# Two layers on eight cores: the order of work up to the first scan, and six of eight gate chunks in the first half

## What was changed

Up to the first scan: TensorE begins with 32 filler matmuls rather than 14 and drops the two behind the modulation columns; ScalarE modulates ahead of the exponential of A's log, and normalises two of the four late chunks that GpSimd normalised; the late half of the input projection runs as one block after the first block of dt's low rank; B and C follow all of that low rank; ScalarE evacuates dt's low rank of the first half ahead of the last two convolution blocks, and C ahead of the second half's softplus rather than among the decays. Among the scans: the eight gate chunks start at tiles 20, 25, 30, 50, 55, 60, 66 and 71 rather than 20, 24, 28, 32, 66, 70, 74 and 78, and VectorE reads each two tiles later rather than in the tile; the late transposes of u move from tiles 40 to 52 to 34 to 46. The skip term clears its bank with its first matmul rather than with one of its own. Some later tiles of the out-projection and the residual shift by one to six.

```diff
--- before.py
+++ after.py
@@ -50,13 +50,13 @@
 SKIP = 3, 6, 9, 12
 LATE_C = 14
 GATES = 17
-EARLY_GATE = 20, 24, 28, 32
-LATE_U = 40, 44, 48, 52
-LATE_GATE = 66, 70, 74, 78
-EARLY_Y = 83, 86, 89, 92
-EARLY_OUT = 95, 96, 103, 104
-X_TILES = 100, 108
-COLUMNS = 110
+GATE_TILES = 20, 25, 30, 50, 55, 60, 66, 71
+LATE_U = 34, 38, 42, 46
+GATES_BEFORE_U = 3
+EARLY_Y = 82, 85, 88, 91
+EARLY_OUT = 94, 96, 100, 102
+X_TILES = 98, 104
+COLUMNS = 106
 U_BANKS = 4, 7, 6, 7
 
 ALU = mybir.AluOpType
@@ -301,7 +301,7 @@
             "dve_step": "DVE",
             "pool_step": "Pool",
 
             "c_silu": "Act: silu of the conditioning",
             "mod_mm": "PE: layer 0's first columns, layer 0's gates, the other columns, layer 1's gates in PSUM",
             "mod_raw": "Act: the other columns out of PSUM",
@@ -318,6 +318,7 @@
             "ln_scale": "DVE: a half's factors and offsets: first layernorm early, late, then the others' early halves",
             "ln_first": "DVE: an early chunk that DVE normalised",
             "ln_early": "Act: an early chunk that Act normalised",
             "ln_norm": "DVE: a late chunk normalised, second and third layernorm",
             "ln_T": "PE: a half transposed",
             "ln_h": "Act: a half modulated, one block of the width",
@@ -549,7 +550,8 @@
 
             def ln_transpose(n, base, th):
                 if th and n == 0:
-                    pe.wait_ge(s["constants_set"], 5 + HC)
+                    pe.wait_ge(s["constants_set"], 5 + HC // 2)
+                    pe.wait_ge(s["ln_late"], HC // 2)
                 elif th:
                     pe.wait_ge(s["ln_norm"], HC * n)
                 else:
@@ -563,13 +565,12 @@
                 last.then_inc(s["ln_T"], 1)
 
             pe.wait_ge(s["constants_set"], 4)
-            keep_warm(14, 0)
+            keep_warm(32, 0)
             pe.wait_ge(s["c_silu"], 1)
             pe.wait_ge(s["ld_mod0"], 16)
             for n in range(2 * KC):
                 last = mod_column(7, [wcol0[:, k, :] for k in range(KC)], n, 0, n)
             last.then_inc(s["mod_mm"], 1)
-            keep_warm(2, 0)
             pe.wait_ge(s["ld_ident"], 16)
             ln_transpose(0, 0, 0)
             keep_warm(3, 4)
@@ -638,21 +639,16 @@
                 in_proj(1, j, j)
 
             pe.wait_ge(s["ld_mix"], 32)
+            pe.wait_ge(s["hc_ready"], 1)
+            low_rank(0, 0, 4)
             for j in range(EC):
+                late_in_proj(j)
+            for j in range(1, EC):
                 pe.wait_ge(s["hc_ready"], j + 1)
                 last = low_rank(0, j, 4)
-                if j == EC - 1:
-                    last.then_inc(s["x_mm"], 1)
-                if j == 1:
-                    bc_by_tokens(0, 0, 5)
-                if j >= 1:
-                    last = bc_by_tokens(0, j, 5)
-                if j == 0:
-                    late_in_proj(0)
-                    late_in_proj(1)
-                if j == 1:
-                    late_in_proj(2)
-                    late_in_proj(3)
+            last.then_inc(s["x_mm"], 1)
+            for j in range(EC):
+                last = bc_by_tokens(0, j, 5)
             last.then_inc(s["bc_mm"], 1)
             pe.wait_ge(s["dtr_ready"], 1)
             for j in range(EC):
@@ -671,10 +667,11 @@
             last.then_inc(s["x_mm"], 1)
             early_u(0)
             c_transpose(0, 1)
-            early_u(1)
             pe.wait_ge(s["dtr_ready"], 2)
             for j in range(EC):
                 dt_proj(1, j)
+                if j == 1:
+                    early_u(1)
 
 
             def input_term(i):
@@ -707,10 +704,9 @@
                     pe.wait_ge(s["dt_ready"], NH * EC)
                     pe.wait_ge(s["skip_ready"], 1)
                     pe.wait_ge(s["bc_out"], 2)
-                clear(c)
                 tokens = slice((th * HC + c) * P, (th * HC + c + 1) * P)
                 for j in range(EC):
-                    mm(ps[:, c, j * P:(j + 1) * P], hc[:, j, tokens], skip[:, j, :], start=False, stop=False)
+                    mm(ps[:, c, j * P:(j + 1) * P], hc[:, j, tokens], skip[:, j, :], start=j == 0, stop=False)
 
 
             def add_state(i):
@@ -748,13 +744,15 @@
                     early_u(3)
                 if i in SKIP:
                     skip_term(0, SKIP.index(i))
-                if i in EARLY_GATE:
-                    c = EARLY_GATE.index(i)
-                    if c:
-                        pe.wait_ge(s["gate_out"], c)
-                    else:
+                if i in GATE_TILES:
+                    c = GATE_TILES.index(i)
+                    if c == 0:
                         pe.wait_ge(s["ld_wing"], 16)
                         pe.wait_ge(s["gate_raw"], 1)
+                    elif c == GATES_BEFORE_U:
+                        pe.wait_ge(s["uT_sb"], 2 * EC)
+                    else:
+                        pe.wait_ge(s["gate_out"], c)
                     gate_proj(c, 7)
                 if i == GATES:
                     pe.wait_ge(s["ld_mod"], 32)
@@ -784,15 +782,8 @@
                     if j:
                         pe.wait_ge(s["uT_sb"], EC + j)
                     else:
-                        pe.wait_ge(s["gate_out"], HC)
+                        pe.wait_ge(s["gate_out"], GATES_BEFORE_U)
                     u_transpose(u_late[j], 7)
-                if i in LATE_GATE:
-                    c = LATE_GATE.index(i)
-                    if c:
-                        pe.wait_ge(s["gate_out"], HC + c)
-                    else:
-                        pe.wait_ge(s["uT_sb"], 2 * EC)
-                    gate_proj(HC + c, 7)
 
                 if NS * EC + LAG <= i < NS * EC + LAG + HC:
                     skip_term(1, i - NS * EC - LAG)
@@ -1191,32 +1182,33 @@
             ln_root(0, 0)
             early_norm(0)
             nc.scalar.preload_act_table_set("exp_and_others")
+            modulate(0, 0, 0, 0, 1, 0, range(1))
             act.wait_ge(s["ld_alog"], 16)
             then(A(alog[:], alog[:], ACT.Exp))
             then(nc.scalar.mul(aneg[:], alog[:], -1.0))
-            modulate(0, 0, 0, 0, 1, 0, range(1))
             nc.scalar.preload_act_table_set("sqrt_and_others")
-            ln_root(0, 1)
             act.wait_ge(s["ld_small"], 16)
             last_tap(0, 0)
+            ln_root(0, 1)
+            act.wait_ge(s["ln_scale"], 2)
+            for c in range(HC, HC + HC // 2):
+                A(xn[:, c, :], x[:, c, :], ACT.Identity, scale=rs[:, c:c + 1], bias=nmr[:, c:c + 1])\
+                    .then_inc(s["ln_late"], 1)
+            last_tap(0, 1)
+            last_tap(0, 2)
             nc.scalar.preload_act_table_set("silu_and_others")
-            last_tap(0, 1)
             conv_silu(0, 0)
-            last_tap(0, 2)
+            modulate(0, 1, 0, 0, 1, 0)
             last_tap(0, 3)
             conv_silu(0, 1)
-            modulate(0, 1, 0, 0, 1, 0)
+            last_tap(1, 0)
             conv_silu(0, 2)
-            last_tap(1, 0)
+            last_tap(1, 1)
             conv_silu(0, 3)
-            last_tap(1, 1)
+            last_tap(1, 2)
             conv_silu(1, 0)
-            last_tap(1, 2)
+            last_tap(1, 3)
             conv_silu(1, 1)
-            last_tap(1, 3)
-            conv_silu(1, 2)
-            conv_silu(1, 3)
-            nc.scalar.preload_act_table_set("softplus")
 
 
             def low_rank_out(th, b):
@@ -1240,10 +1232,14 @@
                 A(dt_[:, j, half(th)], z, ACT.Softplus, bias=bias).then_inc(s["dt_ready"], 1)
 
             low_rank_out(0, 4)
+            conv_silu(1, 2)
+            conv_silu(1, 3)
             bc_out(0, 5)
+            nc.scalar.preload_act_table_set("softplus")
             for j in range(EC):
                 softplus(0, j)
             low_rank_out(1, 0)
+            c_out(0, 1)
             for j in range(EC):
                 softplus(1, j)
             nc.scalar.preload_act_table_set("exp_and_others")
@@ -1284,8 +1280,6 @@
             for i in range(TILES):
                 decay(i)
                 k, j = i // EC, i % EC
-                if i == 1:
-                    c_out(0, 1)
                 if j == 3 and k + 2 < STEPS:
                     times_b(k + 2, 0)
                 if j < 3 and 2 <= k + 1 < STEPS:
@@ -1293,10 +1287,8 @@
                 if i == GATES + 1:
                     act.wait_ge(s["mod_mm"], 2)
                     A(gbc[:, 0].rearrange("p a f -> p (a f)"), ps[:, 7, :], ACT.Copy).then_inc(s["gate_raw"], 1)
-                if i - 1 in EARLY_GATE:
-                    gate_tanh(EARLY_GATE.index(i - 1))
-                if i - 1 in LATE_GATE:
-                    gate_tanh(HC + LATE_GATE.index(i - 1))
+                if i - 1 in GATE_TILES:
+                    gate_tanh(GATE_TILES.index(i - 1))
                 if i == LATE_BC + EC:
                     bc_out(1, 7)
                 if i == LATE_C + 1:
@@ -1459,7 +1451,7 @@
                 .then_inc(s["skip_ready"], 1)
 
```

(15 more changed lines are left out.)

## The program it belongs to

```python
mod = (silu(c) @ wmod)                        # shift, 1 + scale, gate
h = layernorm(x) * (1 + ca) + sa              # 1024 x 256
h, gate = split(h @ in_proj_w.T)              # 512 columns each
h = silu(causal_conv4(h) + conv_b)            # 4 taps, by column
dt, B, C = split(h @ x_proj_w.T, [128, 144])  # low rank of dt, 16 and 16
dt = softplus(dt @ dt_proj_w.T + dt_proj_b)
for t in range(1024):                         # 512 x 16 states
    s = s * exp(dt[t] * A) + dt[t] * h[t] * B[t]
    y[t] = s @ C[t]
y = (y + h * D) * silu(gate)
x = x + ga * (y @ out_proj_w.T)
# then layer 0's LoRA FFN, layer 1's mLSTM block and its MoE
```

## Where the time went without the edit

| what | value |
|---|---|
| time, median of 3 (lowest, highest) | 371.84 us (370.08, 373.15) |
| the profiled execution's own time | 371.09 us |
| its span, slowest core (range over the cores) | 369.3 us (364.5 to 369.3) |
| busy share PE, DVE, ACT, POOL | 89%, 72%, 64%, 49% |
| first scan starts, last scan starts | 62.0 us, 236.4 us |
| 64 scans of the first half, of the second | 73.4 us, 77.5 us busy |

### Its profile

One profiled execution on the slowest core, in us unless ns is written; L12 is line 12 of the kernel. 1 busy time (PEld: TensorE's weight loads), 2 busy tenths in 40 slices (PEclk: granted clock), 3 DMA queues, 4 the chain that ended last, 5 costly groups with the idle time before them and its releaser, 6 DMA issues.

```text
span 369.3 us, 5861 instructions; the slowest of 8 cores (364.5 to 369.3 us)
## 1 busy us (share of the span) xinstructions
PE 328.8 (89%) x2229; PEld 259.4 (70%) x2229; DVE 265.0 (72%) x436; ACT 237.7 (64%) x393; POOL 182.7 (49%) x98
## 2 busy tenths in 40 slices
PE   5699698999999899869989989988887979999895
PEld 1644346988787777757979989976755636777784
DVE  0388525987999999786988999954379637433765
ACT  1585538899999999884999899424337452132321
POOL 1151010699999999789999889801000001000032
PEclk9599989999999999998999999999999999899899
DMA  5930000311011111520241210001999000000000
GB/s 116 293 123 3 0 0 4 120 54 57 34 54 59 57 62 47 175 94 0 55 147 59 55 57 30 0 2 39 299 327 363 21 2 1 0 2 0 2 2 14
DMA packets 10971, 26.11 MB, mean 71 GB/s; under 512 B 2592, under 2 KB 3232, under 8 KB 10176
## 3 DMA queue, kind: packets, MB, share of 16 engines
q1 hardware_dynamic: 10656, 25.72, 22.0%
q10 hardware_dynamic: 288, 0.03, 0.1%
HBM read 25.55 MB, written 0.20 MB: 70 GB/s over the span
## 4 chain that ended last, share of the span: by engine, by line
PE 59%; DVE 17%; ACT 14%; issue 5%; DMA 3%; POOL 1%; POOLq 0%; SPq 0%; DVEq 0%
DVE st_ring L1719 8%; PE ps L699 7%; PE ps L723 7%; ACT sw L1270 4%; ACT dA_ring L1259 4%; PE ps L891 4%; PE ps L587 4%; PE ps L738 3%; PE ps L580 3%; PE ps L1066 3%; DMA wcol<-in_wcol_dram 3%; PE ps L626 2%; PE ps L539 2%; PE ps L697 2%; PE ps L1036 2%
## 5 line engine op out<-in xcount | busy, mean ns | idle before, releaser
L1520 POOL TENSOR_TENSOR st_ring<-st_ring,cbc 128x2048 f32<-128x2048 f32 x31 | 141.3, 4561 | 8.8 <-DVE st_ring L1719 6.7
L1270 ACT ACTIVATE sw<-uT,bct 128x512 f32<-128x512 f32 x120 | 85.4, 712 | 11.8 <-PE ps L699 10.0
L1259 ACT ACTIVATE dA_ring<-dt_,aneg 128x512 f32<-128x512 f32 x128 | 90.4, 710 | 0.0
L699 PE MATMUL ps<-ident,sw 128*128 128x128 f32 x480 | 74.2, 278 | 7.0 <-DVE st_ring L1719 4.9
L1719 DVE TENSOR_TENSOR_SCAN st_ring<-dA_ring,carry,ps 128x512 f32<-128x512 f32 x64 | 77.5, 1266 | 3.6 <-ACT dA_ring L1259 2.1
L1719 DVE TENSOR_TENSOR_SCAN st_ring<-dA_ring,ps 128x512 f32<-128x512 f32 x64 | 73.4, 1203 | 3.3 <-ACT dA_ring L1259 1.2
L723 PE MATMUL ps<-ident,st_ring 128*128 128x128 f32 x512 | 74.5, 274 | 0.2 <-POOL st_ring L1520 0.2
L699 PEld LDWEIGHTS ps<-ident,sw 128*128 128x128 f32 x480 | 54.8, 142 | 14.4 <-DVE st_ring L1719 7.0
L723 PEld LDWEIGHTS ps<-ident,st_ring 128*128 128x128 f32 x512 | 60.2, 143 | 5.3 <-issue 4.2
L1566 POOL TENSOR_TENSOR g<-hT,g 128x512 f16<-128x512 f32 (+1 forms) x6 | 6.7, 1118 | 46.4 <-DVE g L2047 46.4
L1557 POOL TENSOR_TENSOR ks<-kk,wkt 128x512 f32<-128x512 f32 x1 | 1.6, 1576 | 54.1 <-ACT wkt L1398 54.1
(11 more groups left out here) (326 smaller groups left out, 496.9 us busy)
## 6 DMA issues: line engine op xcount, KB each, us to landing
cbc<-c_rows SPq DMA_DIRECT2D x32, 256.0 KB, 3.1
w<-in_w_dram SPq DMA_DIRECT2D x3, 1600.0 KB, 23.4
x<-in_x_dram SPq DMA_DIRECT2D x2, 512.0 KB, 9.9
wmix<-in_win_dram SPq DMA_DIRECT2D x2, 512.0 KB, 11.3
wg<-in_wg_dram SPq DMA_DIRECT2D x1, 1024.0 KB, 9.6
wu<-in_wu_dram SPq DMA_DIRECT2D x1, 1024.0 KB, 12.5
wd<-in_wd_dram SPq DMA_DIRECT2D x1, 1024.0 KB, 15.5
dt_<-in_wcol_dram SPq DMA_DIRECT2D x1, 768.0 KB, 6.3
```

Source lines behind the costliest of these rows:

```text
L699: last = nc.tensor.transpose(dst, sw[:, k % 2, c, j * P:(j + 1) * P], ident[:])
L1259: A(dA_ring[:, i % (2 * EC), :], dt_[:, j, half(th)], ACT.Exp, scale=aneg[:, n, j:j + 1])\
L1270: ins = A(sw[:, k % 2, c, :], uT[:, th * HC + c, :], ACT.Copy, scale=bct[:, th * HC + c, n:n + 1])
L1520: tt(states, states, over(cbc[:, k % RING, :].unsqueeze(1), [P, EC, HT]), ALU.mult).then_inc(s["cmul_done"], 1)
```

## A guess before measuring

Bounds: a TensorE, VectorE and ScalarE chain up to the first scan, then ScalarE, VectorE and GpSimd sharing the load between scans. 6.5 + 2.5 = 9 us off 371.8 gives 362.8 us, range 358 to 368.

## Timing with the edit

New time over old: 0.9674, so faster.

The changed kernel takes 0.9674 of the time before (95% interval 0.9619 to 0.9729): from 371.23 us (median of four executions) to about 359.1 us, 12.1 us less.

The account below looks back on a forecast made before the run.

Parts of the forecast that it names:

- 6.5 us up to the first scan: Before the first scan: the overlapping savings counted as 6.5 us, not their full sum, putting the first scan at about 55.5 us.
- 2.5 us among the scans: Between first and last scan: 3 us gained in the second half, less 0.5 us for the first half.
- the filler: TensorE ahead of the modulation columns: more warming matmuls fill its gap, so columns and following transposes finish 2.5 to 3 us earlier.
- the convolutions: VectorE before the scan: they begin earlier and queue without gaps, through ScalarE's two late chunks and late projections in one block.
- dt: Before the first scan: dt's matmuls no longer stand behind TensorE's 3.15 us gap, after which they took 5.40 us, against 3.60.
- the clock would come back with the gap: dt's eight matmuls before the scan: without TensorE's 3.15 us gap ahead, no longer 5.40 us; the same eight later took 3.60.
- Reading two tiles behind removes VectorE's 7.9 us of idle time: Among the scans: VectorE idles 7.9 us before eight gate reads; reading two tiles later removes most of it.
- the read would buy little there: First half of the scans: removing VectorE's idle time buys little, since ScalarE is full there.
- The first half loses 0.5 us in all: First half of the scans: a 0.5 us loss, set against the second half's 3 us gain.
- priced by their tanh, at 1 us: First half of the scans: two more tanh on the full ScalarE cost about 1 us.
- GpSimd caps the second half's gain at 3 us: Second half of the scans: gates leave the crowded hand-over; GpSimd, waiting only 6.7 us for scans, caps the gain, counted 3 us.

## Afterwards

### Why the prediction was right, and where its terms were off

The forecast was 9 us less, 6.5 us up to the first scan and 2.5 us among the scans. Measured were 12.1 us less (interval 10.1 to 14.1 us, from the ratio). The main cause is the order up to the first scan: with that alone the kernel took 363.4 us, 0.9771 of before, or 8.5 us less. The changes among the scans alone gave 368.7 us, 0.9903, or 3.6 us less. Direction and ranking of the two were as forecast; both terms were too small, by 2 us and by 1 us, and several steps inside them missed, so that the total owes something to luck.

**Ahead of the scan.** The forecast named three things: the filler, the convolutions and dt. On core 5 the first scan starts at 52.62 us rather than 61.99 us. Where these 9.4 us lie, by the starts and ends of the rows on the way there, in us (rounded):

| step, core 5 | before | after | difference |
|---|---|---|---|
| start of the modulation columns | 12.25 | 11.32 | -0.9 |
| from there to the input projection | 7.20 | 4.00 | -3.2 |
| from there to the first convolution on VectorE | 3.01 | 3.41 | +0.4 |
| first to last convolution | 20.54 | 18.28 | -2.3 |
| from there to dt's matmuls | 2.62 | 0.88 | -1.7 |
| from there to the first scan | 16.37 | 14.73 | -1.6 |

The first line is the landing of a load, which the change does not touch.

*The filler.* More filler matmuls ahead of the modulation columns were said to bring these and what follows 2.5 to 3 us forward. On core 5 they did (the second line): the columns went from 3.54 to 1.92 us, with the granted clock from 10 to 20 us at 1.00, the 2.4 GHz level, rather than 0.54; TensorE had idled 5.54 us ahead of them before, and 0.95 us after. The Trainium skill, "TensorE: Matmul & The Clock Gate", section "What's actually happening", puts it as "the default state is throttled, and activity releases the throttle"; the traces agree, with these two rows. But its worth depends on the core. With the short filler put back, all else changed, the input projection started 2.9 us later on the latest core, 1.6 us later in the median, and the kernel took 361.27 us: the filler is worth about 1.2 us of the whole, less than half of what was forecast for it. The long filler makes the early cores wait and the late ones faster, and the time is that of the slowest core.

*The convolutions.* They were to queue without gaps, and do. From the first to the last of VectorE's 24 convolution instructions it took 20.54 us before on every core, and 18.28 us on the six cores after that ran at a granted clock of 0.98 and above (the undisturbed cores below): 2.3 us. At 747 ns each they are 17.9 us of work, so little is left there. Before, VectorE idled among them for GpSimd, which adds three carried-over columns to each block of the late half and in turn waited, through ScalarE, for the late input projection. The groups of these instructions with the engine's idle time at their end, before and after:

```profile
L1672 DVE SCALAR_TENSOR_TENSOR hc<-ps,small,hc 128x511 f32<-128x511 f32 (+2 forms) x24 | 17.7, 747 | 2.8 <-POOL hc L1478 2.3
...
L1666 DVE SCALAR_TENSOR_TENSOR hc<-ps,small,hc 128x511 f32<-128x511 f32 (+2 forms) x24 | 17.6, 746 | 0.7
```

*dt.* The forecast laid the earlier dt to TensorE's gap of 3.15 us, behind which dt's eight matmuls ran at a low clock. The gap is gone, and on core 5 the eight took 3.68 us rather than 5.40 us and began 0.88 us rather than 2.62 us after the last convolution. That the clock would come back with the gap is the step that failed on half of the cores. Before, the eight took 5.40 to 6.49 us on all eight cores; after, they took 3.68 us on three of the six undisturbed cores, and 5.38 to 6.53 us on the other three, although no idle time is named ahead of them there either and TensorE was busy throughout. Core 4 after, its matmuls and its stretch with a granted clock of 0.91:

```profile
37.82 5.38 PE L627 MATMUL ps<-xn,wmix 128*128 128x512 f32 x8
...
30.00:40.00 10.00, 10.00 (x46) 6.34 (x45) 7.43 (x11) 6.28 (x10) 1.94 (x3) 0.91 0.00 0
```

These three cores start the first scan last, at 54.0 to 55.4 us against 51.1 to 52.6 us, so the slowest cores got nothing back from the clock here. What brought the clock down on them is not shown.

What the change puts first here, dt's low rank of the first half evacuated ahead of the last convolutions, is not what moved dt forward: with that step alone put back behind them, undisturbed cores took 356.05 us in the median against 356.2 us. The rows of before show a table load of ScalarE between the last convolution and dt's evacuation (the first two); now the load stands behind the evacuation (the last two):

```profile
43.68 1.28 ACT L1219 ACT_TABLE_LOAD   x1
44.97 0.60 ACT L1226 ACTIVATE xn<-ps 128x512 f32<-128x512 f32 x1
...
34.60 0.60 ACT L1218 ACTIVATE xn<-ps 128x512 f32<-128x512 f32 x1 [1.28 <-PE ps L604]
...
38.38 1.28 ACT L1238 ACT_TABLE_LOAD   x1
```

The Trainium skill, "ScalarE: Activation LUTs", section "What ACT_TABLE_LOAD costs", gives about 1283 ns for the load, and with a drain about 2.66 us for a switch of tables. The trace agrees on the load with 1.28 us and shows no drain here, as the evacuation starts at 44.97 us, right behind it. No run moved the table load alone, so that share is read from the two timelines and not isolated; nor did a run separate the late projections in one block from the chunks that ScalarE took over.

The size: the median core's first scan moved by 6.7 us (60.0 to 53.3 us), and with this part alone the latest core's by 7.0 us (62.0 to 55.0 us), both close to the 6.5 us forecast. The profiled executions themselves took 371.09 us before and 364.13 us with this part alone, so 7.0 us less too. The timed gain of this part, 8.5 us with an interval of 7.1 to 9.9 us, is that of the medians; what the other executions add to it has no trace.

**Among the scans.** Three statements of the forecast have to be judged.

*Reading two tiles behind removes VectorE's 7.9 us of idle time.* It does, to nothing. But idle time of one engine is not time won, and two runs show on what it hangs. The time between the starts of tiles on core 5, in us (its clock stayed up through the hand-over in all four; all four have the new order ahead of the scans; the first two lines also have the late transposes of u as before, and the first one the skip term and the out-projections too):

| gates at tiles | read | 0 to 64 | 64 to 80 | 80 to 127 | all |
|---|---|---|---|---|---|
| of before, 4 apart | in the tile | 82.8 | 28.4 | 61.4 | 172.7 |
| the same | two behind | 83.8 | 28.7 | 63.4 | 175.8 |
| of after, 5 or more apart | in the tile | 86.5 | 23.8 | 63.7 | 174.0 |
| the same | two behind | 84.7 | 23.2 | 63.6 | 171.6 |

At a spacing of four tiles the late read gains nothing: TensorE then waits 5.7 us for the one PSUM bank that all chunks share. At a spacing of five it gains 2.4 us, of which 1.8 us lie in the first half (tiles 0 to 64). The forecast had that half as full of ScalarE's work, so that the read would buy little there; this step failed.

*The first half loses 0.5 us in all.* It lost 1.9 us. The two extra gate chunks were priced by their tanh, at 1 us; read in the tile, they, the new spacing and the moved transposes of u cost 3.7 us (82.8 to 86.5 us), of which the late read takes back half.

*GpSimd caps the second half's gain at 3 us.* Before, the second half (tile 64 to 127) took 91.6 us on four cores and 93.2 us on the others; after, 86.9 us on all undisturbed ones, so it gained 4.7 to 6.3 us. The gain comes where the forecast put it, in the hand-over between the halves: tiles 64 to 80 went from 30.1 to 23.2 us, and to 23.8 us with the new gate tiles read in the tile. The cap was too low, and the forecast missed what stands in the rows of before: in the hand-over TensorE waited 2.05 us for VectorE and then ran at half clock for some 3.4 us (a granted clock of 0.83 over 10 us). Timeline of before, and the stretch around it with its granted clock (the third figure from the right):

```profile
164.97 0.39 PE L528 MATMUL ps<-zero 128*128 128x512 bf16 x1 [2.05 <-DVE gate L1734]
...
167.01 3.09 PE L587 MATMUL ps<-wmix,hT 128*128 128x512 f32 x4
...
160.00:170.00 10.00, 7.95 (x43) 5.73 (x42) 8.93 (x11) 5.73 (x10) 9.66 (x6) 0.83 0.09 26
```

The four matmuls of line 587, a gate chunk, take 3.09 us there, and the chunk before them at 158.42 us took 1.88 us. After, the last chunk (1.98 us) stands ahead of that place, TensorE waits 1.10 us there, and the clock of the stretch stays at 1.00:

```profile
144.48 1.98 PE L588 MATMUL ps<-wmix,hT 128*128 128x512 f32 x4
...
154.04 1.16 PE L709 MATMUL ps<-skip,hc 128*128 128x128 f32 x8 [1.10 <-DVE gate L1728]
...
150.00:160.00 10.00, 7.61 (x63) 6.71 (x62) 10.00 (x12) 8.79 (x15) 9.66 (x6) 1.00 0.30 39
```

What the half clock costs is read from the run with the old gates and the new order up to the scan: tiles 64 to 80 took 28.4 us on the two cores where the clock stayed up and 30.1 us on the six where it fell, so 1.7 us. The wait alone does not decide it: core 5 of that run waited the same 2.05 us, and its clock stayed at 1.00. Without those 1.7 us the changes among the scans are worth 28.4 - 23.2 = 5.2 us in the hand-over, 4.6 us of it without the late reads.

*What was given back.* From tile 80 on the changed kernel is 2.2 us slower than a core before whose clock stayed up there. This is not GpSimd's limit alone: with the old gate tiles and the late reads the stretch took 63.4 us too, although GpSimd then idled 5.8 us for scans. Nor is it the late reads, as it took 63.7 us with the gates read in the tile. Most of the loss falls between tiles 94 and 104 (13.9 to 16.4 us), where the out-projections and residual updates stand that the change moves by up to four tiles. No run moved those alone, so their part stays open.

### What to carry to other kernels

When one engine's wait for another is taken away by reading later, look at who needs the buffer next: with one buffer, a read two tiles behind wants a spacing that leaves room for it, or the wait turns up on the engine that fills the buffer. Take work out of a hand-over, where several engines already wait in turn, before spreading it evenly. Sum the terms on the slowest core and not on a typical one. Look at the granted clock by stretch on every core: with a wait taken away in front of TensorE's matmuls the clock was back on three cores of six here, so it cannot be counted on.

### What the runs showed of the hardware that was not expected

Cores with an undisturbed clock repeat a stretch of 170 us of scans to within 0.1 us (171.54 to 171.62 us on fourteen cores, six of the changed kernel and eight of the one with the changes among the scans alone), so that differences of half a microsecond can be read from one profile once the first scan is taken as zero. What moves them in steps is TensorE's clock: 1.7 us in the hand-over, and 1.7 us more (63.1 against 61.4 us) in the last stretch of four cores before, where on core 7 the granted clock from 210 to 220 us was 0.83, behind a wait of 1.09 us; core 5 had a wait of 1.09 us at the same instructions and kept 1.00. An idle TensorE is not needed for the clock to fall: dt's eight matmuls took 5.38 us on core 4 of the changed kernel, with TensorE busy for all of the 10 us from 30 to 40 us and a granted clock of 0.91, and 3.68 us on core 5 with the same instructions ahead of them. One profile of one core would have shown either.
